# Eight early expert tiles in place of six in a gated cross-attention and mixture-of-experts kernel

## The edit

Eight tiles are early in place of six. They still hold rows of the first six batches alone. TensorE reads the experts of tiles 0 to 5 where it did, and those of tiles 6 and 7 just ahead of `layer1` of tile 6, behind a wait for all pieces of the weights, which stood at the end of the section before. The other engines' loops over the early tiles grow by two, and the tables, the loop and the counters of the late tiles begin at tile 8.

```diff
-EARLY = 6
+EARLY = 8
 EARLY_BATCHES = 6
 PAIRS = FC // 2
...
                 if step == PE_EXPERTS and p == LAST:
                     pe.wait_ge(k.tables_ready, 2)
-                    expert = [k.load_expert(pe, i) for i in range(EARLY)]
+                    expert = [k.load_expert(pe, i) for i in range(EARLY_BATCHES)]
...
                     if i == 0:
                         bank_da[n].wait_read(pe)
+                    if (i, n) == (EARLY_BATCHES, 0):
+                        pe.wait_ge(w_lo, N_PIECES)
+                        expert += [k.load_expert(pe, more) for more in range(EARLY_BATCHES, EARLY)]
                     k.layer1(pe, i, n, None, expert[i])
                 else:
                     if (i, n) == (0, 0):
                         bank_o.wait_read(pe)
                     k.layer2(pe, i, n, None, expert[i])
-            pe.wait_ge(w_lo, N_PIECES)
```

## The program it belongs to

```python
def _L0_xattn_ref(q, kv, Wq, Wkv, Wc):          # 8 batches, 512 rows, 256 columns
    qp = jnp.einsum('bld,ed->ble', q, Wq)
    idx = jnp.argmax(jnp.einsum('bld,bmd->blm', qp, kv), axis=-1)
    mkv = jnp.einsum('bld,ed->ble', jnp.take_along_axis(kv, idx[..., None], axis=1), Wkv)
    ...                                          # softmax attention of 16 heads over mk, mv
    return jnp.einsum('bld,ed->ble', out, Wc)

def _L0_ffn_ref(x, gate_w, w1, b1, w2, b2):      # 8 experts, d_ff 1024, top 2
    ...
    for e in range(E):
        h = jax.nn.gelu(xf @ w1[e] + b1[e], approximate=False)
        out = out + comb[:, e:e + 1] * (h @ w2[e] + b2[e])
    return out.reshape(Bb, Tt, D)

x = x + jnp.tanh(g_xattn[0]) * _L0_xattn_ref(_layernorm(x, axis=-1), ctx_1024, ...)
x = x + jnp.tanh(g_ffn[0]) * _L0_ffn_ref(_layernorm(x, axis=-1), ...)
```

## Baseline

| what | value |
|---|---|
| median of three runs | 945.3 us (944.73 to 946.17) |
| profiled execution | 945.94 us, span 943.8 us |
| PE busy | 828.8 us, 88% |
| DVE busy | 529.8 us, 56% |
| POOL busy | 438.1 us, 46% |
| ACT busy | 378.1 us, 40% |
| chain that ended last | PE 69%, DVE 11%, ACT 6%, issue 5%, POOL 4%, DMA 4% |
| PE from 581 to 592 us | 11.00 of 11.00 us busy, granted clock 1.00 |
| PE from 562 to 570 us | 8.00 of 8.00 us busy, granted clock 0.67 |

### Its profile

How to read it: one execution, slowest core, us unless ns; L and a number is a source line. 1 busy time by engine, 2 the same in 40 slices (tenths; PEclk the granted TensorE clock), 3 DMA queues, 4 the chain that set the end, 5 groups by cost and what they waited for, 6 DMA issues and landing times.

```text
span 943.8 us, 20659 instructions
## 1 busy us (share of the span) xinstructions
PE 828.8 (88%) x6508; PEld 575.4 (61%) x6509; DVE 529.8 (56%) x1560; ACT 378.1 (40%) x772; POOL 438.1 (46%) x475
## 2 busy tenths in 40 slices
PE   3675899899898989797789789999999999999994
PEld 1333345344343534342357678899899899899983
DVE  4584666766767666776255844454444454444441
ACT  1312263635445363657554413333333333333330
POOL 4686373756656535454544551333333333333333
PEclk9976899979898998989799989999999999999998
DMA  5653424453526234232443352123222233321210
GB/s 169 145 103 133 79 69 79 121 95 118 120 90 125 69 98 72 72 125 99 139 155 82 92 131 52 35 48 50 47 45 43 45 56 51 49 45 35 45 15 1
DMA packets 65699, 76.52 MB, mean 81 GB/s; under 512 B 7392, under 2 KB 59360, under 8 KB 65504
## 3 DMA queue, kind: packets, MB, share of 16 engines
q1 hardware_dynamic: 51328, 58.74, 23.9%
q0 software_dynamic: 14304, 16.93, 10.3%
HBM read 47.68 MB, written 29.53 MB: 82 GB/s over the span
## 4 chain that ended last, share of the span: by engine, by line
PE 69%; DVE 11%; ACT 6%; issue 5%; POOL 4%; DMA 4%; SPq 1%; DVEq 0%; ACTq 0%; POOLq 0%
PE ps_o L2538 21%; PE ps_d L2522 10%; PE ps_a L2522 10%; PE ps_d L1217 6%; PE ps_o L1297 5%; PE ps_d L1260 3%; PE ps_e L1322 3%; PE ps_e L1192 3%; PE ps_a L1280 2%; PE ps_e L1175 2%; DVE row_max L967 2%; PE ps_r L2508 2%; ACT prob L785 1%; PE ps_a L1284 1%; DVE top_at L926 1%
## 5 line engine op out<-in xcount | busy, mean ns | idle before, releaser
L2538 PE MATMUL ps_o<-w_split,hidden 128*128 x1248 | 209.3, 275 | 4.3 <-DVE y L2494 4.3
L785 ACT ACTIVATE prob<-ps_a 128x512 f32<-128x512 f32 x192 | 113.0, 603 | 188.4 <-PE ps_a L1280 109.8
L2538 PE MATMUL ps_o<-w_split,h_lo 128*128 x624 | 171.3, 274 | 0.0
L967 DVE TENSOR_REDUCE row_max<-ps_d 128x2 f32<-128x384 f32 x237 | 127.6, 550 | 59.7 <-PE ps_d L1260 58.3
L2438 POOL DMA_INDIRECT out<-y,token_at x78 | 128.3, 1644 | 44.5 <-POOL token_at L2436 29.4
L2538 PEld LDWEIGHTS ps_o<-w_split,hidden 128*128 128x128 bf16 x1248 | 122.9, 99 | 20.6 <-issue 5.2
L2494 DVE TENSOR_TENSOR y<-ps_o,b_all 128x512 f32<-128x512 f32 x39 | 26.9, 691 | 166.5 <-PE ps_o L2538 152.1
L2481 DVE TENSOR_TENSOR h_lo<-hidden 128x512 bf16<-128x512 f32 x156 | 107.3, 729 | 18.8 <-ACT hidden L2454 18.1
L2522 PE MATMUL ps_d<-x_hi,w_split 128*128 128x256 bf16 x624 | 109.0, 273 | 0.0
L2522 PE MATMUL ps_a<-x_hi,w_split 128*128 128x256 bf16 x624 | 108.9, 273 | 0.0
L1260 PE MATMUL ps_d<-k_st,w_split 96*128 96x192 bf16 x474 | 84.8, 268 | 26.7 <-DVE row_max L967 20.2
(11 more groups left out here) (232 smaller groups left out, 1313.8 us busy)
## 6 DMA issues: line engine op xcount, KB each, us to landing
w_stage<-w SPq DMA_DIRECT2D x32, 512.0 KB, 4.5
xg<-queue SPq DMA_DIRECT2D x39, 260.0 KB, 2.7
w_split<-q_split SPq DMA_DIRECT2D x24, 256.0 KB, 8.4
x_in<-x SPq DMA_DIRECT2D x8, 512.0 KB, 4.4
ctx_sb<-ctx_t SPq DMA_DIRECT2D x8, 512.0 KB, 3.7
x<-x SPq DMA_DIRECT2D x8, 512.0 KB, 4.3
q_split<-q_hl SPq DMA_DIRECT2D x16, 256.0 KB, 3.5
out<-x SPq DMA_DIRECT2D x8, 512.0 KB, 5.1
```

What stands on the lines that cost most here:

```text
L785: a.activation(prob[n % 2][:, j, :], ps_a[i % 2][:], ACT.Exp, scale=SCALE).then_inc(exp_ready, 1)
L967: v.tensor_reduce(row_max[:, t, 2 * pair:2 * pair + 2], bank[:, 0:2 * SLOTS].rearrange("p (h r) -> p h r", h=2), AX.X, ALU.max).then_inc(m ...
L2538: last = nc.tensor.matmul(ps_y[:, t, :], hs[s][:, f, token], k.w2_split[:, bass.ds(e, 1), part, f, :].rearrange("p a d -> p (a d)"), start ...
```

## Measured

New time over old: 0.9955, so close to no change.

| what | before | after |
|---|---|---|
| median, same chip | 944.9 us (943.43 to 946.47) | 940.73 us (939.98 to 943.68) |
| ratio, 95% interval | | 0.9955 (0.9944 to 0.9966) |
| span of the profiled execution | 943.8 us | 938.4 us |
| PE busy | 828.8 us | 826.0 us |

What follows compares the result with a forecast made beforehand. TensorE was taken to bound this stretch. With the seam's cost unchanged in its new place and 0.7 us added for register loads, 945.3 + 0.7 gave 946.0 us, range 942.3 to 947.8.

Steps and rivals of the forecast that it cites:

- what the stop was: At the seam after tile 5: TensorE's 3.43 us stop is the step past the skipped general code, not a wait for tile 6's rows.
- The seam with its slow matmuls recurs behind them: Behind tiles 6 and 7, near 579 us: the stop and slow matmuls come again, so nothing is saved.
- the seam's 6.55 us: Where early tiles end and shared code begins: cost of 3.43 + 0.65 + 2.47 us for stop, turn and 48 slower matmuls.
- The way to faster: Behind the moved stop: dense matmuls keep the clock up, returning up to 3.1 us (942.9 us); stop gone too, 939.5; faster 0.2.
- Two register loads ahead of tile 6: On TensorE ahead of tile 6: added loads may show 1.4 us, half taken as hidden, so 0.7 us is added.
- let the tables cancel: Early and late tables: the late ones, two tiles shorter, and the longer early ones cancel, with no net time.

## Afterwards

### Why the prediction was wrong

**The main cause.** With six early tiles, TensorE passed the branch around the general code at 557 to 561 us, while the DMA engines were full with the load of tile 7's rows and the adding of earlier results (share 0.89 to 1.01). With eight, it passes it at 577 to 580 us, where they are nearly idle (0.42, then 0.00). The seam, which is the stretch from the last matmul ahead of the branch to the end of the second layer behind it, fell from 12.23 to 8.59 us, and from 12.29 to 8.91 us in a second pair of profiles. That is 3.4 to 3.6 us of the 4.2 us gained (945 to 941 us, ratio 0.9955, 0.9944 to 0.9966). Under one microsecond of it is the stop, and the rest is matmuls at full clock behind it. That second part was there in both profiles of the changed kernel, but not in one of the same kernel with only the padding of the queues moved: there the seam took 10.19 us.

**What shows it.** Four runs.
- With six early tiles and the two transfers held back until TensorE was past, the stop fell from 3.43 to 2.38 us, the seam to 10.03 us, and the kernel took 944.04 us, 2.6 us under before.
- With eight early tiles and six useless copies put over the same place, the stop grew from 2.27 to 5.24 us, the seam to 12.81 us, and the kernel took 944.71 us, only 1.4 us under the 946.1 us of the kernel before on the same chip.
- With the branch removed, six early tiles took 941.25 us, 5.3 us under before. The stop was gone but for a wait of 1.39 us for VectorE, and the seam took 7.24 us.
- With the branch removed, eight early tiles took 940.09 us, only 1.2 us less than six. The number of early tiles by itself is worth about that.

The link from the transfers to the stop shows in the traces. In each of the nine profiles with the branch, one block of 0.02 MB goes through the profile's queue q8 instruction between TensorE's read of the branch's flag and its first turn. In eight of them that turn starts 1.5 to 1.6 us behind the block's end, and in the ninth, with two register loads added in between, 2.8 us. What differs is how long after the read the block starts: 1.1 to 1.3 us with the DMA engines nearly idle, 2.3 and 2.4 us in the two profiles of the kernel before, and 4.2 us under the added copies. That the block is TensorE's own code is inferred from this fixed distance, as the profile does not name the engine.

**Right: what the stop was.** The prediction said that TensorE did not wait for tile 6's rows, which landed at 557.2 us, ahead of its last matmul at 557.88, and that the stop was the step past the skipped code. Removing the branch removed the stop, and with eight early tiles the load of the next tile's rows was issued 16 us ahead and the stop came all the same. The branch's own record lasts 4.60 us before and 3.52 us after, and from the flag's read to the first turn it is 4.8 us with full DMA engines (share 0.89) and 3.8 us with nearly idle ones (0.00).

**Wrong: "The seam with its slow matmuls recurs behind them", so that nothing is saved.** This is the step that failed. It carried the seam's 6.55 us (3.43 of stop, 0.65 of slower turn, 2.47 of slower second layer) over to its new place unchanged. The excess there was instead 2.27 + 0.26 + 0.19 (turn) + 0.19 (second layer) = 2.91 us. Two terms were taken as fixed that were not:
- The stop. It depends on what the DMA engines do meanwhile: 2.2 to 2.6 us with them nearly idle, 3.4 to 3.5 us among the kernel's own transfers, 5.24 us under the added copies. This gave 0.90 us. The trace of the kernel before had the DMA share of 0.89 beside the stop, and the prediction did not ask what that share would be at 579 us.
- The clock behind the stop. With six early tiles the second layer behind it took 7.71 and 7.67 us, for the most part at the lower level of TensorE's clock (granted share 0.50), and with eight it took 5.43 us at the full level (1.00) in both profiles. With the turn this is 2.74 us of the 3.64.

**How firm the part of the clock is.** It is not a fixed price, as it came in some executions and not in others. With eight early tiles and the padding of the queues moved, the stop was 2.23 us, and the clock fell all the same: the second layer took 7.08 us. With the transfers held back and six early tiles it fell behind a stop of 2.38 us, for a shorter time (6.69 us). In all, it fell in each of the four profiles with a stop of 3.4 us or more, and in two of the five with one of 2.2 to 2.6 us. So the fall came less often behind the shorter stops, but nine profiles do not give its rate, and that the length decides is not shown. A stop of 2.97 to 2.99 us, where TensorE waits for VectorE near 528 us, stands in all eleven profiles: the full level was kept behind it in seven, the first profiles of both kernels among them, and lost in four, the changed kernel's second profile among them (48 matmuls in 7.08 us). The fall varies from one execution to another: of two stops of 2.27 and 2.23 us, the first kept the level and the second lost it.

**The way to faster was seen, with a reason that did not hold.** The prediction named 942.9 us for the case that the clock stays up because dense matmuls precede the stop. With two register loads added to the stop of the changed kernel, the clock fell behind 3.75 us of stop and after 38 us without a pause (second layer 7.08 us). So dense work was no protection there from a stop as long as the old one. Whether it helps behind a short stop is open: with 38 us of it or more the clock stayed in three of four profiles with stops of 2.2 to 2.6 us, and with 16 us of it, six early tiles and the transfers held back, it fell in the only one.

**A term of cost that was zero.** Two register loads ahead of tile 6 were put at 0.7 us. They took nothing: the first layer follows the turn at once, at 557.18 us.

**A gain that was not foreseen: 0.65 us ahead of the seam.** From the turn of the last batch's rows to tile 3's second layer, the kernel took 28.3 us with six early tiles and 27.7 us with eight, the same in every profile that was read for it. VectorE's late tables are 0.13 us shorter (5.46 and 5.33 us from the first to the last of them), and the wait behind them 0.5 us shorter, with a register load of 0.34 us in place of 0.88. The prediction let the tables cancel. That the later padding of the queues is the reason was tried and fell: with the padding back at 537.6 us the stretch stayed at 27.6 us. Why that load is faster stays open.

### What to carry to other kernels

A stop at a branch was not a fixed price here (2.2 to 5.2 us in the eight profiles with no register loads added in it): read the DMA share beside it, and ask what the share will be where the branch moves. Moving the jump to where the DMA queues are quiet went with 3.4 to 3.6 us less here, of which under one was the stop itself, which the runs tie to the transfers, and the rest matmuls that kept the full clock, which they did in some executions and not in others. And moving a seam further is not better by itself: with ten early tiles the time was 944.99 us (ratio 0.9993 to six). In the one execution profiled, the slowest of eleven, VectorE stood for 6.38 us around its branch past the same code, and TensorE waited 1.52 us for it.

### What the runs showed of the hardware

- The step of TensorE past skipped code grew with transfers that had nothing to do with it: stops of 2.38, 3.43 and 5.24 us at DMA shares of 0.04, 0.89 and 1.05 in the two microseconds around its start. The record of its branch lasted 3.56, 4.60 and 6.52 us in these three.
- In nine profiles with the branch, TensorE's first work behind it started 1.5 to 1.6 us after the end of a 0.02 MB block on the queue q8 instruction (2.8 us where two register loads stood between). The block started 1.1 us after the flag's read in the changed kernel, 2.3 us in the kernel before, and 4.2 us among six added copies of 260 KB.
- The granted clock could fall while TensorE stood or once it was at work again. In the two profiles of the kernel before it fell from 1.00 to 0.50 some 2.6 us into the stop, 0.8 to 0.9 us ahead of the next matmul (560.5 against 561.31 us). Under the added copies it was 1.00 through 5.2 us of stop and fell at 584.2 us, just behind the first matmul.
- The same stop (2.27 and 2.23 us) was followed by matmuls at full clock in one execution (48 in 5.43 us) and at the lower level in another (48 in 7.08 us).
